# Expert gates spread by transfers through device memory in a decoder layer, with a new order around the last softmax

## What was changed

The product with `select`, its PSUM banks' copies to `gate_all`, and the table itself are gone. The transposed gate rows (8 x 512) are now copied by VectorE, written to device memory by one transfer, and read back by eight transfers, one for each expert, each of which puts one row on all 128 partitions; `gate_all` has a place for each expert now and lies on the space of the attention's values. The gates aren't split into a high and a low part any more.

The order past the last softmax is new: up products stand between the last attention products in another order and their banks are others, the router's logits of the second half and the gates of the first half come in step 2, and VectorE adds the first experts later, two in step 3 and two in step 4. A GELU on a constant stands on ScalarE right behind the last exponential. The down product turns over three PSUM banks, not two.

GpSimd spreads one tile of keys more before its rounds and the last in round 0, makes `rank` in round 9, splits five of the eight w2 matrices alone, and computes the second half's router exponential as a power of e.

```diff
+    gates_dram = nc.dram_tensor("gates_dram", [CHUNKS, E, CH], F32, kind="Internal").ap()
-        gate_rows = sb("gate_rows", [2 * E, TILES * P], F32R)
+        gate_rows = sb("gate_rows", [E, CHUNKS, CH])
-        gate_all = yT[:, 0].rearrange("p (n t) -> p n t", n=2)[:, :, 0:CH]
+        gate_all = vals[:].rearrange("p (e n) h v -> p e (n h v)", e=E)
...
+        def weigh_slot(v):
+            return (min(v, UNITS - 2) + 1) % 2
+        def down_bank(j):
+            return (probsT_ps[:, 0, :], probsT_ps[:, 1, :], dve_ps[:, :])[j % 3]
         def up_bank(n):
-            return scores_ps[:, int(n % FC in (1, 2)), n % FC // 2, :]
+            return scores_ps[:, n % FC // 2, n % 2, :]
-        EXP1_STEP, EXP2_STEP, ROWS_STEP = 2, 3, E - 2
+        GATES0_STEP, EXP1_STEP, EXP2_STEP, ROWS_STEP, W2_ACT = 2, 5, 6, 7, 3
...  SyncE
+            for c in range(CHUNKS):
+                sp.wait_ge(gate_rows_ready, c + 1)
+                sp.dma_start(gates_dram[c], gate_rows[:, c, :]).then_inc(gates_out[c], 16)
+                sp.wait_ge(gates_out[c], 16)
+                sp.wait_ge(pv_ready, UNITS)
+                for e in range(E):
+                    if c > 0:
+                        sp.wait_ge(term_ready, (c - 1) * E + e + 1)
+                    sp.dma_start(gate_all[:, e, :], gates_dram[c, e].partition_broadcast(P)).then_inc(gate_in[e], 16)
...  ScalarE
+                if t == UNITS - 1:
+                    router_exp(0, 0)
                 exponentials(t)
                 w1_leading(t)
+            act.wait_ge(consts, 6)
+            nc.scalar.activation(gelu_first[:], euler[:], ACT.Gelu)
-            router_exp(0, 0)
             probsT_copy(UNITS)
-            yT_copy(UNITS)
             gelu(0)
             gelu(1)
-            yT_copy(UNITS + 1)
             gelu(2)
+            yT_copy(UNITS)
             gelu(3)
             leading(3)
             gelu(4)
+            yT_copy(UNITS + 1)
             gelu(5)
-            yT_copy(UNITS + 2)
             router_exp(0, 1)
             gelu(6)
             gelu(7)
             leading(7)
-            rows_copy(0)
-            gate_copy(0)
+            yT_copy(UNITS + 2)
...  in each step
-                gate_copy(g - 1)
...  TensorE
+                    if j == 2:
+                        pe.wait_ge(gate_rows_ready, 1)
+                    elif j > 2:
+                        pe.wait_ge(term_ready, j - 2)
...
             weigh(UNITS)
+            probs_transpose(UNITS)
             up(1)
-            probs_transpose(UNITS)
+            project(UNITS + 1)
             xn_transpose(UNITS)
-            project(UNITS + 1)
+            up(2)
             weigh(UNITS + 1)
+            up(4)
+            up(3)
+            project(UNITS + 2)
             xn_transpose(UNITS + 1)
-            up(2)
-            project(UNITS + 2)
-            up(3)
-            up(4)
             up(5)
-            xn_transpose(UNITS + 2)
             up(6)
             up(7)
-            for t in range(UNITS, UNITS + 4):
-                logits(t)
             down(0)
-            gate_transpose(0)
-            cast_gate(0)
+            xn_transpose(UNITS + 2)
             for g in range(2, STEPS + 1):
...
-                cast_gate(g - 1)
+                if g == GATES0_STEP:
+                    gate_transpose(0)
                 down(g - 1)
+                if g == GATES0_STEP:
+                    for t in range(UNITS, UNITS + 4):
+                        logits(t)
...  VectorE
+            def rows_copy(c):
+                dve.wait_ge(gateT_ready, c + 1)
+                nc.vector.tensor_copy(gate_rows[:, c, :], (dve_ps, act_ps)[c][0:E, :]).then_inc(gate_rows_ready, 1)
             def add_expert(g):
-                dve.wait_ge(gate_all_ready, g + 1)
+                dve.wait_ge(gate_in[e], 16 * (c + 1))
...
                     remainder(n)
-                add_expert(g - 1)
+                    if g == GATES0_STEP and n % FC == 0:
+                        rows_copy(0)
+                    if g in (GATES0_STEP + 1, GATES0_STEP + 2) and n % FC == 1:
+                        add_expert(2 * g - 6)
+                if g == GATES0_STEP:
+                    router_logits(1)
+                elif g == GATES0_STEP + 1:
+                    add_expert(1)
+                else:
+                    add_expert(g - 1)
...  GpSimd
-            for tile in range(3, 6):
+            for tile in range(3, TILES - 1):
                 spread_tile(tile)
...
-            def tables(u):
-                if u == 1:
+            def ranks(u):
+                if u == TILES + 1:
                     for e in range(E):
                         link(nc.gpsimd.memset(rank[:, e:e + 1], float(E - e)))
-                if u == 2:
-                    blank = yT[0:2 * E, 1, :].rearrange("p (e m) -> p e m", m=P)
-                    link(nc.gpsimd.memset(blank, 0.0))
-                    link(nc.gpsimd.affine_select(out=blank, in_=blank, ...))
-                    nc.gpsimd.affine_select(out=select[:], in_=blank, ...).then_inc(select_ready, 1)
...
-                if u + 6 < TILES:
-                    spread_tile(u + 6)
-                tables(u)
+                if u == 0:
+                    spread_tile(TILES - 1)
+                ranks(u)
...
+            def w2_leading(e):
+                pool.wait_ge(w2_in[e], 16)
+                nc.gpsimd.tensor_copy(w2_hi[:, e].rearrange("p k d -> p (k d)"), raw(E + e)).then_inc(w2_hi_ready, 1)
-            for e in range(TPC, E):
+            for e in range(W2_ACT, E):
+                w2_leading(e)
                 w2_remainder(e)
+            router_exp(1)
```

More of the change, by code:

```diff
@@ L1 @@
+import math
 from contextlib import ExitStack
@@ L93, in build_decoder_layer @@
         rw_sb = sb("rw_sb", [D, E])
-        select = sb("select", [2 * E, E, P], F32R)
         ident = sb("ident", [P, P])
+        euler = sb("euler", [P, 1])
+        gelu_first = sb("gelu_first", [P, 1])
         ident_bf = sb("ident_bf", [P, P], BF16)
@@ L127, in build_decoder_layer @@
         gate = sb("gate", [P, TILES, E])
-        gate_parts = sb("gate_parts", [P, TILES, 2, E], F32R)
         w2_hi, w2_lo = (sb(n, [P, E, FC, D], F32R) for n in ("w2_hi", "w2_lo"))
@@ L193, in build_decoder_layer @@
         logits_ready, logits_used, rchain, r_exp_in, r_exp = sem("logits_ready"), sem("logits_used"), sem("rchain"), sem("r_exp_in"), sem("r_exp")
-        gate_parts_ready = sem("gate_parts_ready")
-        gateT_ready, gate_rows_ready, gate_all_ready = sem("gateT_ready"), sem("gate_rows_ready"), sem("gate_all_ready")
+        gate_ready, gateT_ready, gate_rows_ready = sem("gate_ready"), sem("gateT_ready"), sem("gate_rows_ready")
+        gates_out, gate_in = [sem(f"gates_out{c}") for c in range(CHUNKS)], [sem(f"gate_in{e}") for e in range(E)]
         w2_hi_ready, w2_lo_ready, h_hi_ready, h_lo_ready = (
             sem("w2_hi_ready"), sem("w2_lo_ready"), sem("h_hi_ready"), sem("h_lo_ready"))
-        gate_cast, select_ready, term_ready, accT_ready, accT_used = sem("gate_cast"), sem("select_ready"), sem("term_ready"), sem("accT_ready"), sem("accT_used")
+        term_ready, accT_ready, accT_used = sem("term_ready"), sem("accT_ready"), sem("accT_used")
         up_ready, gelu_ready, down_ready, acc_ready = sem("up_ready"), sem("gelu_ready"), sem("down_ready"), sem("acc_ready")
@@ L243, in summed_bank @@
         def summed_bank(p):
-            return probsT_ps[:, (E - 1) % 2, :] if p < LATE - 1 else scores_ps[:, 0, p - LATE + 1, :]
-        cast_bank = [dve_ps, act_ps]
+            return act_ps if p < LATE - 1 else scores_ps[:, 0, p - LATE + 1, :]
+        def weigh_slot(v):
+            return (min(v, UNITS - 2) + 1) % 2
+        def down_bank(j):
+            return (probsT_ps[:, 0, :], probsT_ps[:, 1, :], dve_ps[:, :])[j % 3]
         def up_bank(n):
-            return scores_ps[:, int(n % FC in (1, 2)), n % FC // 2, :]
-        EXP1_STEP, EXP2_STEP, ROWS_STEP = 2, 3, E - 2
+            return scores_ps[:, n % FC // 2, n % 2, :]
+        GATES0_STEP, EXP1_STEP, EXP2_STEP, ROWS_STEP, W2_ACT = 2, 5, 6, 7, 3
         block = stack.enter_context(nc.Block())
@@ L443, in w1_leading @@
                     nc.scalar.copy(w1_hi[:, e, :], raw(e)).then_inc(w1_hi_ready, 1)
-                if 3 * TPC <= t < UNITS:
+                if 3 * TPC <= t < 3 * TPC + W2_ACT:
                     w2_leading(t - 3 * TPC)
@@ L450, in w2_leading, with router_exp @@
                 nc.scalar.copy(w2_hi[:, e].rearrange("p k d -> p (k d)"), raw(E + e)).then_inc(w2_hi_ready, 1)
+            def router_exp(c, i):
+                tiles = slice(c * TPC, (c + 1) * TPC)
+                act.wait_ge(r_exp_in, 2 * c + i + 1)
+                if i == 0:
+                    nc.scalar.activation(r_buf[:, 2, tiles], r_buf[:, 1, tiles], ACT.Exp).then_inc(r_exp, 1)
+                else:
+                    nc.scalar.activation(r_one[:, 4, tiles], r_one[:, 3, tiles], ACT.Tanh, scale=-0.5).then_inc(r_exp, 1)
             for t in range(UNITS):
```

(116 more changed lines are left out.)

## The computation

```python
x = _layernorm(x + _attn(x, x, x, ..., causal=True), ln1_g, ln1_b)
x = _layernorm(x + _attn(x, enc, enc, ..., causal=False), ln2_g, ln2_b)
x = _layernorm(x + _moe(x, ...), ln3_g, ln3_b)

def _moe(x, rw, rb, w1, b1, w2, b2):
    router_weights = softmax(xf @ rw + rb)
    topw, topi = top_k(router_weights, 2)
    topw = softmax(topw)
    combine = zeros((T, E)).at[arange(T)[:, None], topi].add(topw)
    h = gelu(einsum('td,edf->etf', xf, w1) + b1[:, None, :])
    eo = einsum('etf,efd->etd', h, w2) + b2[:, None, :]
    out = einsum('etd,te->td', eo, combine)
```

## Where the time went without the edit

| what | value |
|---|---|
| median of 3 runs (lowest, highest) | 207.16 us (207.03, 207.93) |
| the profiled execution's own time, its span | 208.0 us, 206.2 us |
| busy over the span: PE, DVE, ACT, POOL | 90%, 77%, 73%, 39% |
| PE busy from 110 us to 146 us of the span | 36.00 us of 36.00 us |
| mean granted TensorE clock | 0.986 |
| `select` table on POOL, from 40.1 us: three instructions | 0.94, 1.09 and 1.08 us |
| `rank` table on POOL, at 35.1 us: eight instructions | 1.19 us |
| one key-spreading instruction on POOL | 1.89 us |

### Its profile

How to read it: one execution, slowest core, us unless ns; L and a number is a source line. 1 busy time by engine, 2 the same in 40 slices (tenths; PEclk the granted TensorE clock), 3 DMA queues, 4 the chain that set the end, 5 groups by cost and what they waited for, 6 DMA issues and landing times.

```text
span 206.2 us, 4769 instructions
## 1 busy us (share of the span) xinstructions
PE 185.0 (90%) x1727; PEld 129.8 (63%) x1727; DVE 159.0 (77%) x321; ACT 150.0 (73%) x268; POOL 81.4 (39%) x120
## 2 busy tenths in 40 slices
PE   3999799969989999976779999999999999999970
PEld 2466456447666566665547777777787777787660
DVE  4596788854998999985886879786667897666685
ACT  3357577754878677759868999998777987777810
POOL 7399499889388247767700202220000200000002
PEclk9999999996999999999999999999999999999997
DMA  4554311132123101211000000000000001000001
GB/s 112 172 113 90 112 51 22 27 114 63 27 73 99 54 3 36 69 54 52 3 0 2 0 0 3 0 0 0 0 3 2 2 5 46 0 3 0 0 0 51
DMA packets 12935, 7.54 MB, mean 37 GB/s; under 512 B 2633, under 2 KB 11633, under 8 KB 12913
## 3 DMA queue, kind: packets, MB, share of 16 engines
q1 hardware_dynamic: 12496, 7.05, 12.9%
q10 hardware_dynamic: 416, 0.20, 0.4%
HBM read 6.19 MB, written 0.52 MB: 33 GB/s over the span
## 4 chain that ended last, share of the span: by engine, by line
PE 59%; DVE 21%; POOL 9%; issue 5%; ACT 4%; DMA 1%; DVEq 0%; POOLq 0%; ACTq 0%
PE probsT_ps L795 22%; PE scores_ps L774 7%; PE scores_ps L775 6%; PE scores_ps L776 6%; DVE rsum L956 5%; DVE probs L946 4%; PE scores_ps L624 3%; DVE top L933 2%; PE scores_ps L563 2%; POOL spread L1204 2%; POOL w_lo L1272 2%; PE dve_ps L810 2%; PE act_ps L810 2%; POOL xn L1263 2%; PE scores_ps L678 1%
## 5 line engine op out<-in xcount | busy, mean ns | idle before, releaser
L1037 DVE TENSOR_TENSOR h_lo<-probs,h_hi 128x512 fp32r<-128x512 f32 x64 | 43.5, 691 | 18.9 <-ACT h_hi L478 18.7
L486 ACT ACTIVATE probs<-scores_ps,bias_cols 128x512 f32<-128x512 f32 x64 | 44.2, 705 | 9.2 <-PE scores_ps L776 9.1
L478 ACT CAST h_hi<-probs 128x512 fp32r<-128x512 f32 x64 | 40.6, 638 | 0.0
L1289 POOL TENSOR_TENSOR rstd<-ve,neg_half 128x2 f32<-128x2 f32 (+1 forms) x3 | 2.8, 934 | 64.0 <-DVE ve L1080 64.0
L795 PE MATMUL probsT_ps<-h_hi,w_hi 128*128 128x512 f32 (+1 forms) x68 | 27.4, 402 | 0.0
L795 PE MATMUL probsT_ps<-h_lo,w_hi 128*128 128x512 f32 (+1 forms) x68 | 25.9, 381 | 0.0
L774 PE MATMUL scores_ps<-y2T_hi,w_hi 128*128 128x512 f32 x64 | 25.8, 403 | 0.0
L795 PE MATMUL probsT_ps<-h_hi,w_lo 128*128 128x512 f32 (+1 forms) x68 | 25.8, 379 | 0.0
L775 PE MATMUL scores_ps<-y2T_lo,w_hi 128*128 128x512 f32 x64 | 25.1, 392 | 0.0
L776 PE MATMUL scores_ps<-y2T_hi,w_lo 128*128 128x512 f32 x64 | 24.9, 390 | 0.0
L933 DVE TENSOR_REDUCE top<-scores_ps 128x16 f32<-128x1024 f32 x16 | 19.5, 1220 | 5.7 <-PE scores_ps L624 5.7
(11 more groups left out here) (159 smaller groups left out, 348.4 us busy)
## 6 DMA issues: line engine op xcount, KB each, us to landing
raw_sb<-in_L_xattn_e_w SPq DMA_DIRECT2D x8, 256.0 KB, 3.7
x_sb<-in_L_xattn_e_w SPq DMA_DIRECT2D x8, 256.0 KB, 3.0
ctx_sb<-in_ctx SPq DMA_DIRECT2D x2, 256.0 KB, 6.4
spread<-keysT SPq DMA_DIRECT2D x32, 16.0 KB
x_sb<-in_x SPq DMA_DIRECT2D x1, 256.0 KB, 2.9
out<-x_sb SPq DMA_DIRECT2D x1, 256.0 KB, 2.3
out<-x_sb SPq DMA_DIRECT2D x2, 128.0 KB, 1.9
x_sb<-in_x ACTq DMA_DIRECT2D x1, 128.0 KB, 3.0
```

Source lines behind the costliest of these rows:

```text
L478: nc.scalar.copy(h_hi[:, n % (2 * FC), :], h_raw[:, n % 4, :]).then_inc(h_hi_ready, 1)
L486: nc.scalar.activation(h_raw[:, n % 4, :], up_bank(n), ACT.Gelu, bias=bias_cols[:, i:i + 1]).then_inc(gelu_ready, 1)
L1037: nc.vector.tensor_tensor(h_lo[:, slot, :], h_raw[:, n % 4, :], h_hi[:, slot, :].bitcast(F32), ALU.subtract).then_inc(h_lo_ready, 1)
```

## Timing with the edit

The edit saved 7.9% of the run time.

The kernel takes 191.03 us (190.27 to 191.21, four runs) against 207.12 us of the kernel before on the same chip. The ratio is 0.9208 with a 95% interval of 0.9174 to 0.9243: 16.1 us less. The profiled execution before, from which the rows are read, took 208.0 us, 0.8 us more than the median; the profiled one after took 191.21 us.

A forecast was written before the change was run, and what follows sets the result against it. The prediction took TensorE to bound the expert steps, with VectorE, TensorE and GpSimd taking turns in the attention rounds before; 6.5 + 4 + 3.8 = 14.3 us saved gave 192.9 us, range 189.5 to 196.5 us.

The forecast's parts named there:

- the spreading product that each expert step no longer has: In the steady expert steps: removing TensorE's gate-spreading product saves 0.43 us each, fifteen times, 6.5 us.
- GpSimd's table in the attention rounds: In GpSimd's attention rounds: moving the table fill away returns 2.05 us of TensorE idle and 1.7 us of clock, 3.8 us.
- The opening of the expert part: At the expert part's start: TensorE's waits for gates, copy and normalised tiles, plus the GELU table load; 4 of 5.0 us.
- VectorE's two experts a step and the transfers: New costs expected to hide; if slow transfers cost each of sixteen steps 1 us, about 209 us; slower had chance 0.03.

## Review

### Why the prediction was right

The forecast was 192.9 us, by three terms that sum to 14.3 us; the kernel took 191.03 us against 207.12 us, 16.1 us less. The direction, the range and the places of the three gains hold; one size was too small, and one cost was not seen. The misses have opposite signs, so that the total came closer than its largest term; that part is luck.

**The main cause is the spreading product that each expert step no longer has.** In the expert part TensorE is the limit, and the product costs a step 0.6 us: 6.12 us a step before, 5.51 us after. With 14 of the 16 products and their copies left out of the old kernel, and nothing else changed, it took 198.97 us: 8.1 us less, half of the whole gain, and 9.3 us for 16 at that rate (0.58 us each).

**The step of the forecast that was mis-sized is this term.** It took 0.43 us for a product, its entry on the chain, times fifteen, 6.5 us; the product measured 0.58 us by the run and 0.62 us by the start gaps, times sixteen. The product has 16 rows of weights where its neighbours have 128. Its own weight load is not hidden (0.35 us of idle time ahead of it), nor is the next one (0.24 us), and the product behind it starts late too. The down products carried 0.21 us of it, 2.96 us for twelve instead of 2.75 us. The difference of two steps with and without it would have given the size; its own entry didn't. The Trainium skill, "TensorEngine Tiling (Array Packing)", section "Key Properties", says that a change of the tiling mode drains TensorE. The gaps of 0.32, 0.42 and 0.34 us where 0.23 us is the rule agree with that, though no run here shows in which mode the product ran. Nor does a run show that it is the 16 rows that cost: a gap of 0.32 us also stands behind four transposes with all 128 rows (101.90 to 102.22 us in the kernel after). That it waits for semaphores is not enough to explain it: the first of the down products waits for some too, and without a spreading product ahead of it starts 0.24 us behind its neighbour (159.95 to 160.19 us in the kernel after).

**GpSimd's table in the attention rounds was taken about right in sum, not in its parts.** The forecast took 2.05 us of idle time and 1.7 us of clock, 3.8 us together. With the old order of GpSimd alone put back (the table, the ranks and the keys' spreading), the kernel took 194.11 us, 3.1 us more, and in the profiled execution TensorE was idle again for 2.3 us and its granted clock at 0.70 for the five microseconds behind. But two of its four executions, with a mean granted clock of 0.996, were 2.5 and 2.8 us slower than the kernel after, and two with 0.982 were 3.3 and 3.7 us slower: by an estimate from these four, about 0.8 us goes with the clock, and by their mean clock it does not fall every time.

**The opening of the expert part gave about the 4 us of the forecast in the traces, but no run shows them alone.** The forecast took 4 us of 5.0 us of waits and table load. In the traces the second down product comes 9.96 us earlier; 3.93 us of that are the attention's, 2 x 0.62 us two spreading products, 0.79 us the logits that only moved behind it, and 4.0 us are left: a remainder, in which the waits for GpSimd's tiles and the first half's gates are gone. With the old order past the last softmax put back alone the kernel took 197.28 us, 6.3 us more. The 2.1 us of waits for GpSimd's tiles and the table load of 1.28 us on the chain came back, as the forecast has it. Beyond that the gates came 5.6 us later, TensorE waited 3.3 us for them and its granted clock fell to 0.57 from 106 to 110 us, where twelve down products took 4.30 us instead of 2.76 us. So that run doesn't price the order in the old kernel: GpSimd now splits five w2 matrices at that time, and beside them a router instruction of VectorE took 1.27 us that took 0.19 us in the kernel before.

**The cost that the forecast didn't see is between GpSimd and VectorE.** It named VectorE's two experts a step and the transfers as what must hide. The transfers did hide: no gate is waited for by more than a fraction of a microsecond in the kernel after. But VectorE's subtraction of 0.69 us took up to 1.79 us while GpSimd cast and split matrices, and VectorE, with the late experts to add, is the chain from 111 to 134 us. From down product 2 to down product 7 the kernel took 29.19 us (137.74 - 108.55) where five steps of 5.51 us and the gate transposes of 0.60 us make 28.15 us: 1.0 us was given back. How much of it is GpSimd's doing and how much comes of two experts a step was not separated. With the five casts on ScalarE VectorE's subtractions were at 0.64 us beside transfers at up to 385 GB/s while GpSimd was idle, and at 1.79 us beside a subtraction of GpSimd while no transfer ran, so it is GpSimd that slows them. The Trainium skill, "SBUF — State Buffer", section "Who interferes with whom", says that a VectorE instruction with two inputs in SBUF contends with a GpSimd instruction that reads SBUF. The subtraction is of that kind, and its 1.09 us beside a cast and 1.79 us beside a subtraction agree.

**The sum closes, but the opening is its remainder.** By the two profiled executions: 3.9 us in the attention, 4.0 us in the opening, 16 x 0.62 = 9.9 us for the products, less 1.0 us, are 16.8 us; the span is 16.7 us shorter. With the 3.1 us that the run with GpSimd's old order gives for the attention it is 16.0 us, against 16.1 us between the medians. Since the 4.0 us is what the other terms leave up to the second down product, this checks the products and the 1.0 us behind it, and not the 4.0 us. Against the forecast the products gave 3.4 us more, the attention 0.7 us less, and 1.0 us went to the cost that it put at nothing.

**What stays open.** How the 1.0 us could be had back wasn't shown: with the casts moved to ScalarE the kernel took 194.69 us, since the gates' write stood behind a w2 load in SyncE's order and was 2.6 us later, and VectorE waited 3.6 us for it; the rest of its 3.7 us was not followed. The executions with the old opening order took 195.98 and 196.21 us at a mean granted clock of 0.985, and 198.36 and 198.54 us at 0.978; why the clock differs was not shown, and only a trace of 196.21 us is at hand.

### What to carry to other kernels

The price of a small product between large ones is the difference of two steps, or the sum of the start gaps around it, not its own entry: its own and the next weight load count too. Where an engine off the limit (here GpSimd) shows up as the last wait, look at what it does there that nobody needs yet; a lower clock behind the idle time costs too (here about 0.8 us, and not in every execution). When work is moved to GpSimd, look which VectorE instructions will run beside it, and when a transfer joins a queue, look what its program waits for ahead of it.

### What the runs showed that was not expected

A product with 16 rows of weights between products with 128 costs 0.62 us by the start gaps and 0.58 us by the run, where a product with 128 rows and as many columns costs 0.23 us. VectorE's router instruction on 32 elements per partition took 1.27 us instead of 0.19 us beside a subtraction of GpSimd. With the casts on ScalarE, eight transfers that put 2 MB on all partitions ran at up to 385 GB/s, and VectorE's subtractions beside them kept their 0.64 us while GpSimd was idle.
